# Weight roundings cut into eighths, and Wk used piece by piece at the start of a two-branch token mixer on Trainium2

## The chip, the cores and the metric

The kernel runs on the 8 NeuronCores of one Trainium2 chip. Each core works on two of the sixteen sequences, with all the weights, and no core talks to another. The metric is the device time of the slowest core, in microseconds (us). Engines are named as in the profile: PE is the matmul engine (PEld its weight load), DVE, ACT and POOL are the vector, scalar and GpSimd engines, SP the engine that issues most DMAs.

## The reference

```python
xn = _layernorm(x, axis=-1)                       # (16, 4096, 1024), no gain, no bias
# branch 1: linear attention, 16 heads of 64
q, k, v = split_heads(xn @ wq.T), split_heads(xn @ wk.T), split_heads(xn @ wv.T)
qf, kf = elu(q) + 1, elu(k) + 1
k_sum = sum(kf, axis=-2)                          # over the tokens
denom = sum(qf * k_sum, axis=-1) + 1e-6
kv = einsum('bhsd,bhse->bhde', kf, v)            # summed over the tokens s
att = ((qf @ kv) / denom) @ wo.T + bo
# branch 2: channel mix with a shift by one token
x_prev = xn shifted by one token, zero first
xr = mu_r * xn + (1 - mu_r) * x_prev
xk = mu_k * xn + (1 - mu_k) * x_prev
ffn = sigmoid(xr @ W_r) * (square(relu(xk @ W_k)) @ W_v)
return x + att + ffn
```

This is the reference written short. The shift stays within a sequence of 4096 tokens.

## The kernel before

**Two phases.** Phase 1 goes over the 64 token groups of 128 tokens (32 per sequence) and reduces each sequence to two things: the matrix M = sum over tokens of xn times kf (1024 by 1024), and the sum of kf. Because kv = kf times (xn Wv), the values are never computed: M is multiplied by Wv once per sequence (`kv_turned`, L230). Phase 2 goes over the 16 tiles of 512 tokens: q, the channel mix and the two output products. Phase 2 needs five more weights in bf16; phase 1 needs Wk and Wv.

**A group in phase 1.** SP loads 128 rows of x in float32 (`load_x`, L798, 512 KB, four buffers `x_tm`). DVE takes the moments (`sums` L392, `moments` L399), ACT turns the variance into a reciprocal root (`rstd`, L628 and L631), DVE writes the normalised group as bf16 (`apply`, L405, which frees the x buffer). PE transposes it (`x_transposes`, L182), ACT copies the transpose to SBUF (`x_evacuate`, L640), and every four groups SP stores it for phase 2 (L843). PE multiplies by each half of Wk, eight matmuls a half (`k_half`, L195); ACT does a Relu and an Exp (`k_exp`, L651 and L654), DVE combines (`k_feature`, L414), giving kf. POOL adds kf to the running sum (L768, L771).

**M blocks.** M is accumulated by chunks of groups: a first chunk of 4 groups, then mostly chunks of 8. For each chunk PE does 16 blocks (`m_block`, L206: eight columns of blocks for each half of kf), each over all groups of the chunk, and DVE adds each block to M in SBUF (`m_add`, L431 for the first chunk of a sequence, L434 else). The blocks of a chunk are spread behind the Wk halves of the next chunk's groups (`blocks_behind`). Two PSUM banks, 4 and 5, alternate for them, so a block waits for the add of the one but last.

**Order.** Every engine has a program written out by hand, run in order; semaphores tie them together. From group 4 on, one loop sets the order; groups 0 to 3 have their own listing in `tensor`, `vector` and `scalar`. There Wk comes in by four DMAs of 1 MB (`load_w`, L813), in a staging buffer (its second half lies in the room of Wv), and `w_cast` turns each into bf16, half on ACT (L621) and half on DVE (L386). 14 matmuls on zeros (L237) run ahead of the first transposes.

**Roundings.** POOL issues, between its additions, one DMA that reads Wv in float32 and writes it as bf16 to SBUF (L780, behind group 4), and one each for the five weights of phase 2, from float32 to bf16 inside HBM (L783, behind groups 10, 17, 24, 31 and 38); each reads 4 MB and writes 2 MB. SP loads the five rounded weights at the end of phase 1.

## Time and profile before

| | |
|---|---|
| median of 3 runs | 1646.87 us (1646.22 to 1747.63) |
| the profiled execution | 1659.21 us; span of its slowest core, 7: 1657.7 us |
| spans of its cores | 1635.0 to 1657.7 us |
| PE busy, core 7 | 1617.7 us (98%) |
| DVE, ACT, POOL busy | 1113.0, 733.5, 305.3 us |
| moved by DMA | 183.05 MB, mean 110 GB/s |

### The profile page before, as it was taken

How to read it: one execution, taken by the hardware profiler on the slowest of the kernel's cores; microseconds unless marked ns; L12 is line 12 of the kernel's file. 1: busy time of each engine (PE TensorE's matmuls, PEld its weight loads, DVE VectorE, ACT ScalarE, POOL GpSimd, SP SyncE). 2: the span in 40 equal slices, each digit the busy share in tenths (PEclk: the TensorE clock that was granted, in tenths of full speed). 3: DMA queues.
4: the chain of work that ended last, by engine and by line, in shares of the span. 5: the costliest groups of instructions: out<-in, count | busy, mean ns of one | idle time of the engine just before them, and what ended most of it. 6: DMA issues, size and time to landing. Idle time of an engine off the chain costs nothing.

```text
span 1657.7 us, 25730 instructions; the slowest of 8 cores (1635.0 to 1657.7 us)
## 1 busy us (share of the span) xinstructions
PE 1617.7 (98%) x7998; PEld 744.0 (45%) x7998; DVE 1113.0 (67%) x1627; ACT 733.5 (44%) x1247; POOL 305.3 (18%) x146
## 2 busy tenths in 40 slices
PE   6899799999999999999999999999999999999999
PEld 2344344544445444444444444444444444444444
DVE  4765556766657676686766768677686766768664
ACT  4565344555543634434344343454434344353440
POOL 1333222323230111020111201111110110201101
PEclk8999899999999999999999999999999999999999
DMA  7687574944334523323333323222322233322321
GB/s 242 150 150 133 129 140 96 187 128 125 103 128 168 157 100 93 98 85 94 103 91 89 95 81 115 81 90 92 93 96 86 91 93 106 97 84 92 93 75 70
DMA packets 85429, 183.05 MB, mean 110 GB/s; under 512 B 5424, under 2 KB 56624, under 8 KB 84016
## 3 DMA queue, kind: packets, MB, share of 16 engines
q1 hardware_dynamic: 82512, 168.82, 33.9%
q0 software_dynamic: 2784, 12.58, 6.1%
q8 instruction: 68, 1.11, 0.3%
q14 instruction: 65, 0.53, 0.1%
HBM read 141.53 MB, written 62.91 MB: 123 GB/s over the span
## 4 chain that ended last, share of the span: by engine, by line
PE 89%; DMA 6%; DVE 2%; ACT 1%; issue 1%; SPq 0%; DVEq 0%; ACTq 0%
PE B L278 13%; PE B L364 13%; PE B L350 13%; PE B L334 13%; PE B L295 13%; PE B L206 11%; PE B L195 10%; DMA x_tm<-x 5%; PE B L182 1%; DMA wst<-wk 1%; PE B L306 1%; DVE bnst L392 0%; PE B L230 0%; PE B L319 0%; DMA ae<-rec 0%
## 5 line engine op out<-in xcount | busy, mean ns | idle before, releaser
L790 POOL TENSOR_TENSOR xb<-xb,bo_bc 128x1024 f32<-128x1024 f32 x64 | 162.6, 2542 | 968.7 <-DMA xb<-x 919.0
L206 PE MATMUL B<-kf_tm,xn_tm 128*128 128x512 bf16 x1024 | 244.1, 383 | 20.0 <-DVE MT L434 11.2
L195 PE MATMUL B<-WT_wk,XF 128*128 128x512 bf16 x1024 | 247.1, 385 | 6.5 <-ACT XF L640 3.0
L350 PE MATMUL B<-WT_wvf,k_act 128*128 128x512 bf16 x1024 | 239.3, 379 | 0.0
L334 PE MATMUL B<-WT_wr,xr 128*128 128x512 bf16 x1024 | 239.3, 379 | 0.0
L295 PE MATMUL B<-xk,WT_wkf 128*128 128x512 bf16 x1024 | 227.4, 379 | 0.0
L743 ACT ACTIVATE th<-B 128x512 f32<-128x512 f32 x128 | 76.1, 595 | 335.9 <-PE B L334 236.9
L278 PE MATMUL B<-XF,WT_wq 128*128 128x512 bf16 x1024 | 224.1, 379 | 0.0
L771 POOL TENSOR_TENSOR ks<-ks,kf_tm 128x1024 f32<-128x1024 f32 x62 | 132.1, 2130 | 321.4 <-DVE kf_tm L414 321.4
L414 DVE SCALAR_TENSOR_TENSOR kf_tm<-B,ae 128x512 bf16<-128x512 f32 x128 | 88.0, 688 | 149.3 <-PE B L206 112.5
L714 ACT ACTIVATE ae<-ae 128x512 f32<-128x512 f32 x128 | 80.2, 630 | 197.6 <-DVE ae L567 197.6
L206 PEld LDWEIGHTS B<-kf_tm,xn_tm 128*128 128x128 bf16 x1024 | 100.3, 98 | 144.6 <-issue 27.7
L295 PEld LDWEIGHTS B<-xk,WT_wkf 128*128 128x128 bf16 x1024 | 99.1, 98 | 123.3 <-issue 5.9
L334 PEld LDWEIGHTS B<-WT_wr,xr 128*128 128x128 bf16 x1024 | 100.2, 98 | 120.8
L350 PEld LDWEIGHTS B<-WT_wvf,k_act 128*128 128x128 bf16 x1024 | 100.2, 98 | 120.8
L278 PEld LDWEIGHTS B<-XF,WT_wq 128*128 128x128 bf16 x1024 | 100.0, 98 | 120.1
L601 DVE SCALAR_TENSOR_TENSOR th<-th,B 128x512 f32<-128x512 f32 x128 | 87.6, 684 | 97.5 <-PE B L350 97.4
L195 PEld LDWEIGHTS B<-WT_wk,XF 128*128 128x128 bf16 x1024 | 98.4, 99 | 118.1 <-issue 16.3
L651 ACT ACTIVATE ae<-B 128x512 f32<-128x512 f32 x128 | 76.4, 597 | 150.4 <-PE B L195 150.4
L555 DVE TENSOR_TENSOR qm<-qm,ae 128x512 bf16<-128x512 bf16 x128 | 48.0, 437 | 129.3 <-DMA ae<-rec 129.3
L613 DVE TENSOR_TENSOR xb<-th,xb 128x512 f32<-128x512 f32 x128 | 122.7, 959 | 13.7 <-DVE th L608 0.5
L480 DVE SCALAR_TENSOR_TENSOR xk<-XF,omu,ae 128x512 bf16<-128x512 bf16 x128 | 126.7, 990 | 0.0
(71 smaller groups left out, 1715.9 us busy)
## 6 DMA issues: line engine op xcount, KB each, us to landing
x_tm<-x SPq DMA_DIRECT2D x64, 512.0 KB, 6.2
xb<-x SPq DMA_DIRECT2D x64, 512.0 KB, 3.6
y<-xb SPq DMA_DIRECT2D x63, 512.0 KB, 2.7
xnt<-XF SPq DMA_DIRECT2D x16, 1024.0 KB, 8.0
...
```

The lines of the kernel that those rows point to most:

```text
L195: m = pe.matmul(PS[n % 3][:, :], XF[q][:, c, ts], WT["wk"][:, c, HS[h]], start=(c == 0), stop=(c == NCH - 1))
L206: m = pe.matmul(PS[4 + mb % 2][:, :], xn_tm[xslot(gg)][:, j * 128:(j + 1) * 128], kf_tm[gg % 16][:, HS[h]], start=(gg == g0), stop=(gg == ...
L278: m = pe.matmul(PS[dc % 4][:, :], WT["wq"][:, c, dc * 128:(dc + 1) * 128], XF[q][:, c, 16:528], start=(c == 0), stop=(c == NCH - 1))
L295: m = pe.matmul(PS[4 + dc % 2][:, :], WT["wkf"][:, c, dc * 128:(dc + 1) * 128], xk[:, c, :], start=(c == 0), stop=(c == NCH - 1))
L334: m = pe.matmul(PS[par][:, :], xr[ti % 2][:, c, gs], WT["wr"][:, c, HS[par]], start=(c == 0), stop=(c == NCH - 1))
L350: m = pe.matmul(PS[2 + par][:, :], k_act[:, c, gs], WT["wvf"][:, c, HS[par]], start=(c == 0), stop=(c == NCH - 1))
L364: m = pe.matmul(PS[4 + par][:, :], qm[:, c, gs], PW[s][:, c, HS[par]], start=(c == 0), stop=(c == NCH - 1))
L414: dve.scalar_tensor_tensor(kf_tm[gg % 16][:, HS[h]], PS[n % 3][:, :], 0.0, eT[n % 2], ALU.max, ALU.add).then_inc(sem["dv_kf"], 1)
L480: dve.scalar_tensor_tensor(xk[:, c, :], XF[tj % 2][:, c, 15:527], omu[:, NCH + c:NCH + c + 1], prod, ALU.mult, ALU.add).then_inc(sem["dv_m ...
L613: dve.tensor_tensor(xb[ga % 3][:, HS[par]], th[par], xb[ga % 3][:, HS[par]], ALU.add).then_inc(sem["dv_y"], 1)
L771: gp.tensor_tensor(ks, ks, kf_tm[gg % 16], ALU.add).then_inc(sem["gp_ks"], 1)
L790: gp.tensor_tensor(xb[ga % 3], xb[ga % 3], bo_bc, ALU.add).then_inc(sem["gp_xb"], 1)
```

## The change

The opening loads x for all four groups first, then Wk in eight DMAs of 512 KB. ACT and DVE each cast one of the two 128-row chunks in a piece. PE no longer finishes a half of Wk for one group before the next: `k_piece(p, gg)` does the two matmuls of piece p for group gg, into one PSUM bank for each of the four groups (0, 1, 2 and 7), and goes through the pieces. The zero matmuls number 24, 6 and 2, around the first two transposes, and use bank 5. M blocks start after all four groups, four of them before group 4 and the rest one slot later than before. From group 4 on POOL issues an eighth of Wv behind each group (groups 4 to 11), and an eighth of a phase-2 weight behind each of the groups 12 to 51: 48 DMAs, each reading 512 KB and writing 256 KB, where there were 6.

```diff
+    def k_bank(n):
+        return (0, 1, 2, 7)[n % 4] if n < 2 * G0 else n % 3
+    def k_bank_user(n):
+        return n - 4 if n < 2 * G0 else 4 + n % 3 if n < 2 * G0 + 3 else n - 3
...
         if n == 0:
-            return (0, 0, 0) if h == 0 else (0, (0, 1, 2, 4)[gg], (1, 2, 4, 5)[gg])
+            return (0, 0, 0)
         if n == 1:
-            return (0, min(5 + i, 16), min(6 + i, 16))
+            return (0, min(4 + i, 16), min(5 + i, 16))
...
+        def k_piece(p, gg):
+            h, n = p // 4, job(gg, p // 4)
+            ts = slice(16 + gg * 128, 144 + gg * 128)
+            pe.wait_ge(sem["ac_wc"], p + 1)
+            pe.wait_ge(sem["dv_wc"], p + 1)
+            if p == 0:
+                pe.wait_ge(sem["ac_xt"], gg + 1)
+            if p == 4:
+                pe.wait_ge(sem["dv_kf"], k_bank_user(n) + 1)
+            for c in (2 * (p % 4), 2 * (p % 4) + 1):
+                m = pe.matmul(PS[k_bank(n)][:, :], XF[0][:, c, ts], WT["wk"][:, c, HS[h]],
+                              start=(c == 0), stop=(c == NCH - 1))
+            if p % 4 == 3:
+                m.then_inc(sem["pe_k"], 1)
...
+        zeros(24)
         x_transposes(0)
+        zeros(6)
         x_transposes(1)
-        k_half(0, 0)
...
+        zeros(2)
+        for p in range(2):
+            for gg in range(2):
+                k_piece(p, gg)
+        for gg in range(2, G0):
+            x_transposes(gg)
+        for gg in range(2, G0):
+            for p in range(2):
+                k_piece(p, gg)
+        for p in range(2, 8):
+            for gg in range(G0):
+                k_piece(p, gg)
+        m_blocks(0, 0, 2)
+        x_transposes(G0)
+        m_blocks(0, 2, 4)
...
             if gg == 4:
-                gp.wait_ge(sem["ac_wc"], 4)
-                gp.wait_ge(sem["dv_wc"], 4)
-                gp.dma_start(WT["wv"], w_h["wv"]).then_inc(sem["d_wv"], 16)
-            if gg in (10, 17, 24, 31, 38):
-                nm = P2W[(gg - 10) // 7]
-                gp.dma_start(wb_h[nm], w_h[nm].rearrange("p c n -> p (c n)"),
-                             max_dma_last_dim=8192).then_inc(sem["d_ws"], 16)
+                gp.wait_ge(sem["ac_wc"], 8)
+                gp.wait_ge(sem["dv_wc"], 8)
+            if 4 <= gg < 12:
+                gp.dma_start(WT["wv"][:, gg - 4, :], w_h["wv"][:, gg - 4, :]).then_inc(sem["d_wv"], 16)
+            if 12 <= gg < 52:
+                nm, c = P2W[(gg - 12) // 8], (gg - 12) % 8
+                gp.dma_start(wb_h[nm][:, c * C:(c + 1) * C], w_h[nm][:, c, :]).then_inc(sem["d_ws"], 16)
```

**PE at the opening.** kvT are the zero matmuls, `ident_sb,xn_tm` a transpose (xn_tm_97 to _100 are groups 0 to 3, _101 group 4), `WT_wk,XF` the Wk product, `kf_tm,xn_tm` an M block's four matmuls. Before, from the start to the first M block:

```order
L237 MATMUL B<-kvT_48 128x512 x14
L182 MATMUL B<-ident_sb,xn_tm_97 128x128 x8
L182 MATMUL B<-ident_sb,xn_tm_98 128x128 x8
L195 MATMUL B<-WT_wk,XF_45 128x512 x8
L182 MATMUL B<-ident_sb,xn_tm_99 128x128 x8
L195 MATMUL B<-WT_wk,XF_45 128x512 x8
L182 MATMUL B<-ident_sb,xn_tm_100 128x128 x8
L195 MATMUL B<-WT_wk,XF_45 128x512 x24
L206 MATMUL B<-kf_tm_77,xn_tm_97 128x512
L206 MATMUL B<-kf_tm_78,xn_tm_98 128x512
L206 MATMUL B<-kf_tm_79,xn_tm_99 128x512
L206 MATMUL B<-kf_tm_80,xn_tm_100 128x512
```

Now, to the end of the second M block:

```order
L258 MATMUL B<-kvT_48 128x512 x24
L190 MATMUL B<-ident_sb,xn_tm_97 128x128 x8
L258 MATMUL B<-kvT_48 128x512 x6
L190 MATMUL B<-ident_sb,xn_tm_98 128x128 x8
L258 MATMUL B<-kvT_48 128x512 x2
L214 MATMUL B<-WT_wk,XF_45 128x512 x8
L190 MATMUL B<-ident_sb,xn_tm_99 128x128 x8
L190 MATMUL B<-ident_sb,xn_tm_100 128x128 x8
L214 MATMUL B<-WT_wk,XF_45 128x512 x56
L226 MATMUL B<-kf_tm_77,xn_tm_97 128x512
L226 MATMUL B<-kf_tm_78,xn_tm_98 128x512
L226 MATMUL B<-kf_tm_79,xn_tm_99 128x512
```

All 64 Wk matmuls of the four groups (8 and 56) now stand ahead of the first M block; before there were 40 ahead of it, and 24 stood among five blocks.

**ACT at the opening**, from the last copy of a transpose of the four groups. `XF` is such a copy, `WT_wk<-` a cast, `ae<-B` and `ae<-ae` the Relu and Exp of one half of kf. Before:

```order
L640 ACTIVATE XF_45<-B 128x8x128
L621 ACTIVATE WT_wk<-WT_wv 128x2x512
L651 ACTIVATE ae<-B 128x512
L654 ACTIVATE ae<-ae 128x512
L621 ACTIVATE WT_wk<-WT_wv 128x2x512
L651 ACTIVATE ae<-B 128x512
L654 ACTIVATE ae<-ae 128x512
```

Now:

```order
L675 ACTIVATE XF_45<-B 128x8x128
L656 ACTIVATE WT_wk<-wst_117 128x512
L686 ACTIVATE ae<-B 128x512
L689 ACTIVATE ae<-ae 128x512
L656 ACTIVATE WT_wk<-WT_wv 128x512
L686 ACTIVATE ae<-B 128x512
L689 ACTIVATE ae<-ae 128x512
L656 ACTIVATE WT_wk<-WT_wv 128x512
L686 ACTIVATE ae<-B 128x512
L689 ACTIVATE ae<-ae 128x512
L656 ACTIVATE WT_wk<-WT_wv 128x512
L686 ACTIVATE ae<-B 128x512
```

Each of the four Relu and Exp pairs of the first half of Wk now has a cast of the second half behind it, of half the length of those before; before, only the last two had one.

**POOL**, around the first rounding. `ks<-ks,kf_tm` is the running sum of one group. Before:

```order
L771 TENSOR_TENSOR ks<-ks,kf_tm_80 128x1024
L771 TENSOR_TENSOR ks<-ks,kf_tm_81 128x1024
L780 DMA WT_wv<-wv 128x8192
L771 TENSOR_TENSOR ks<-ks,kf_tm_82 128x1024
L771 TENSOR_TENSOR ks<-ks,kf_tm_83 128x1024
L771 TENSOR_TENSOR ks<-ks,kf_tm_84 128x1024
L771 TENSOR_TENSOR ks<-ks,kf_tm_85 128x1024
L771 TENSOR_TENSOR ks<-ks,kf_tm_86 128x1024
L771 TENSOR_TENSOR ks<-ks,kf_tm_87 128x1024
L783 DMA wq_b<-wq 512x2048
```

Now:

```order
L810 TENSOR_TENSOR ks<-ks,kf_tm_80 128x1024
L810 TENSOR_TENSOR ks<-ks,kf_tm_81 128x1024
L820 DMA WT_wv<-wv 128x1024
L810 TENSOR_TENSOR ks<-ks,kf_tm_82 128x1024
L820 DMA WT_wv<-wv 128x1024
L810 TENSOR_TENSOR ks<-ks,kf_tm_83 128x1024
L820 DMA WT_wv<-wv 128x1024
L810 TENSOR_TENSOR ks<-ks,kf_tm_84 128x1024
L820 DMA WT_wv<-wv 128x1024
L810 TENSOR_TENSOR ks<-ks,kf_tm_85 128x1024
```

The one DMA of Wv (128x8192) is now eight of 128x1024, with one addition between two of them, and the eighths of Wq follow at once from group 12.

## Rows read from the trace of the kernel before

**Rows 1.** The page: part 2 (slices of 41 us) and part 4 (the chain of waits).

```profile
PE   6899799999999999999999999999999999999999
...
DMA  7687574944334523323333323222322233322321
...
PE B L278 13%; PE B L364 13%; PE B L350 13%; PE B L334 13%; PE B L295 13%; PE B L206 11%; PE B L195 10%; DMA x_tm<-x 5%; PE B L182 1%; DMA wst<-wk 1%; PE B L306 1%; DVE bnst L392 0%; PE B L230 0%; PE B L319 0%; DMA ae<-rec 0%
```

**Rows 2.** Spans and granted clock of the cores.

```profile
core 1: 1635.0 us, clock 0.997
...
core 7: 1657.7 us, clock 0.992
```

**Rows 3.** First matmul of phase 2 (line L278), core 1, then core 7: count, duration, first start.

```profile
L278 PE MATMUL B<-XF,WT_wq x64: 376/379/379, 504.3 to 521.6; 128*128 128x512 bf16 x64
...
L278 PE MATMUL B<-XF,WT_wq x64: 377/379/379, 525.8 to 543.2; 128*128 128x512 bf16 x64
```

**Rows 4.** PE's waits, core 1, 51 to 530 us: us in total, times, longest.

```profile
PE B L206 <- DVE MT L431: 2.1, 1, 2.1
PE B L195 <- ACT XF L640: 1.2, 2, 0.7
```

**Rows 5.** The chain in order of time, core 7: start us, us, what.

```profile
57.42 18.48 DMA x_tm<-x
...
144.60 28.59 DMA x_tm<-x
```

**Rows 6.** Busy time by stretch, core 7: stretch, length, engines, then granted clock, DMA share, GB/s.

```profile
14.00:23.00 9.00, 5.99 (x20) 2.42 (x21) 4.48 (x9) 4.20 (x8) 0.00 (x0) 0.50 0.98 332
...
170.00:180.00 10.00, 4.69 (x12) 1.65 (x13) 6.46 (x12) 0.50 (x2) 2.04 (x1) 0.53 0.53 163
400.00:450.00 50.00, 50.00 (x269) 24.16 (x268) 31.53 (x56) 26.32 (x49) 14.55 (x7) 1.00 0.38 117
```

**Rows 7.** DMA issues of the page: count, size of each, us from issue to landing.

```profile
x_tm<-x SPq DMA_DIRECT2D x64, 512.0 KB, 6.2
...
wq_b<-wq POOLq DMA_DIRECT2D x1, 2048.0 KB, 32.8
```

**Rows 8.** The opening of core 7 in order of time: start us, us, engine, line, what.

```profile
3.61 4.71 PE L237 MATMUL B<-kvT 128*128 128x512 bf16 x14 [3.61 <-POOL km L759]
...
10.85 0.61 PE L182 MATMUL B<-ident_sb,xn_tm 128*128 128x128 bf16 x8 [2.53 <-DVE xn_tm L405]
...
11.80 1.06 ACT L621 ACTIVATE WT_wk<-wst 128x1024 bf16<-128x1024 f32 x1 [1.12 <-DMA wst<-wk]
...
13.38 1.29 DVE L392 BATCH_NORM_STATS2 bnst<-x_tm 128x6 f32<-128x512 f32 x2 [0.88 <-DMA x_tm<-x]
...
14.17 1.87 PE L195 MATMUL B<-WT_wk,XF 128*128 128x512 bf16 x4 [1.82 <-ACT XF L640]
...
17.57 1.06 ACT L621 ACTIVATE WT_wk<-wst 128x1024 bf16<-128x1024 f32 x1 [2.88 <-DMA wst<-wk]
...
19.22 0.81 DVE L405 TENSOR_SCALAR xn_tm<-x_tm,mv,rsd 128x1024 bf16<-128x1024 f32 x1 [0.94 <-ACT rsd L631]
...
27.66 0.59 ACT L651 ACTIVATE ae<-B 128x512 f32<-128x512 f32 x1
28.34 0.63 ACT L654 ACTIVATE ae<-ae 128x512 f32<-128x512 f32 x1
28.87 1.04 ACT L621 ACTIVATE WT_wk<-WT_wv 128x1024 bf16<-128x1024 f32 x1
29.07 0.69 DVE L414 SCALAR_TENSOR_TENSOR kf_tm<-B,ae 128x512 bf16<-128x512 f32 x1 [1.78 <-ACT ae L654]
...
36.59 0.68 DVE L431 COPY MT<-B 128x512 f32<-128x512 f32 x1
```

**Rows 9.** PE at group 5's first Wk product, core 1, then core 7.

```profile
51.27 1.89 PE L195 MATMUL B<-WT_wk,XF 128*128 128x512 bf16 x8
...
51.81 1.89 PE L195 MATMUL B<-WT_wk,XF 128*128 128x512 bf16 x8
```

More of the change, by code:

```diff
@@ L235, in tensor, with zeros @@
         pe.wait_ge(sem["gp_init"], 1)
-        for i in range(14):
-            pe.matmul(PS[7][:, :], kvT[0][:, 0:128], kvT[0][:, 0:512], start=True, stop=True)
+        def zeros(count):
+            for i in range(count):
+                pe.matmul(PS[5][:, :], kvT[0][:, 0:128], kvT[0][:, 0:512], start=True, stop=True)
+        zeros(24)
         pe.wait_ge(sem["d_id"], 16)
         x_transposes(0)
+        zeros(6)
         x_transposes(1)
-        k_half(0, 0)
-        x_transposes(2)
-        k_half(1, 0)
-        x_transposes(3)
-        k_half(2, 0)
-        k_half(3, 0)
-        for gg in range(G0):
-            k_half(gg, 1)
-            if gg == 2:
-                x_transposes(G0)
-            m_blocks(*blocks_behind(gg, 1))
+        zeros(2)
[13 more added lines that the diff above has]
+        m_blocks(0, 2, 4)
         for gg in range(G0, NGG):
@@ L384, in w_cast @@
             dve.wait_ge(sem["d_w%d" % i], 16)
-            cs = slice(4 * (i % 2) + 2, 4 * (i % 2) + 4)
-            dve.tensor_copy(WT["wk"][:, cs, HS[i // 2]],
-                            wst[i // 2][:, cs, :]).then_inc(sem["dv_wc"], 1)
+            c = 2 * (i % 4) + 1
+            dve.tensor_copy(WT["wk"][:, c, HS[i // 4]],
+                            wst[i // 4][:, c, :]).then_inc(sem["dv_wc"], 1)
         def sums(gg):
@@ L413, in k_feature @@
                 dve.wait_ge(sem["gp_ks"], gg - 15)
-            dve.scalar_tensor_tensor(kf_tm[gg % 16][:, HS[h]], PS[n % 3][:, :], 0.0, eT[n % 2],
+            dve.scalar_tensor_tensor(kf_tm[gg % 16][:, HS[h]], PS[k_bank(n)][:, :], 0.0, eT[n % 2],
                                      ALU.max, ALU.add).then_inc(sem["dv_kf"], 1)
@@ L422, in m_add @@
                 if n == LAST[0]:
[L423 removed]
+                    dve.wait_ge(sem["ac_wc"], 8)
                 else:
@@ L489, in vector @@
         apply(0)
-        apply(1)
-        w_cast(0)
         sums(2)
         moments(2)
+        apply(1)
+        sums(3)
+        w_cast(0)
+        moments(3)
+        apply(2)
         w_cast(1)
-        apply(2)
-        sums(3)
-        moments(3)
+        apply(3)
+        w_cast(2)
+        w_cast(3)
         k_feature(0, 0)
-        apply(3)
+        w_cast(4)
         k_feature(1, 0)
-        w_cast(2)
+        w_cast(5)
         k_feature(2, 0)
-        w_cast(3)
+        w_cast(6)
         k_feature(3, 0)
+        w_cast(7)
         sums(4)
         moments(4)
+        apply(4)
         k_feature(0, 1)
-        m_adds(*blocks_behind(0, 1))
-        apply(4)
+        sums(5)
         k_feature(1, 1)
-        m_adds(*blocks_behind(1, 1))
-        sums(5)
         moments(5)
+        m_add(0, 0)
         k_feature(2, 1)
-        m_adds(*blocks_behind(2, 1))
         apply(5)
+        m_add(0, 1)
+        k_feature(3, 1)
         sums(6)
+        m_add(0, 2)
         moments(6)
+        m_add(0, 3)
         dve.wait_ge(sem["d_mu"], 16)
@@ L619, in w_cast @@
             act.wait_ge(sem["d_w%d" % i], 16)
-            cs = slice(4 * (i % 2), 4 * (i % 2) + 2)
-            act.activation(WT["wk"][:, cs, HS[i // 2]],
-                           wst[i // 2][:, cs, :], AF.Identity).then_inc(sem["ac_wc"], 1)
+            c = 2 * (i % 4)
+            act.activation(WT["wk"][:, c, HS[i // 4]],
+                           wst[i // 4][:, c, :], AF.Identity).then_inc(sem["ac_wc"], 1)
         def rstd(gg):
@@ L650, in k_exp @@
                 act.wait_ge(sem["dv_kf"], n - 1)
-            act.activation(aT[n % 2], PS[n % 3][:, :], AF.Relu,
+            act.activation(aT[n % 2], PS[k_bank(n)][:, :], AF.Relu,
                            scale=-1.0).then_inc(sem["ac_krl"], 1)
@@ L670, in scalar @@
         rstd(1)
+        x_evacuate(0)
+        rstd(2)
+        x_evacuate(1)
         w_cast(0)
-        x_evacuate(0)
-        x_evacuate(1)
+        rstd(3)
         w_cast(1)
-        rstd(2)
+        x_evacuate(2)
+        w_cast(2)
+        x_evacuate(3)
+        w_cast(3)
         k_exp(0, 0)
-        x_evacuate(2)
-        rstd(3)
+        w_cast(4)
         k_exp(1, 0)
-        x_evacuate(3)
-        w_cast(2)
+        w_cast(5)
         k_exp(2, 0)
-        w_cast(3)
+        w_cast(6)
         k_exp(3, 0)
+        w_cast(7)
         rstd(4)
@@ L811, in load_w @@
         def load_w(i):
-            cs = slice(4 * (i % 2), 4 * (i % 2) + 4)
-            sp.dma_start(wst[i // 2][:, cs, :],
-                         w_h["wk"][i // 2, :, cs, :]).then_inc(sem["d_w%d" % i], 16)
+            cs = slice(2 * (i % 4), 2 * (i % 4) + 2)
+            sp.dma_start(wst[i // 4][:, cs, :],
+                         w_h["wk"][i // 4, :, cs, :]).then_inc(sem["d_w%d" % i], 16)
         def load_p2w(nm):
@@ L818, in load_p2w @@
                          wb_h[nm]).then_inc(sem["d_" + nm], 16)
-        load_x(0)
-        load_x(1)
-        load_w(0)
-        load_x(2)
-        load_w(1)
-        load_x(3)
-        load_w(2)
-        load_w(3)
+        for gg in range(4):
+            load_x(gg)
+        for i in range(8):
+            load_w(i)
         sp.dma_start(mu, mu_h).then_inc(sem["d_mu"], 16)
```

17 lines of the change are left out of this document (6 added, 11 removed), and 1 row of the table SEM_NAMES.

## The prediction

> **What bounds the kernel now.** I read the page's slices first [rows 1]. PE is busy nine tenths or more in nearly every slice; the exceptions all lie in the first eight (the first third of the span, phase 1), where the DMA engines are busiest. The chain of waits runs through PE and, for 5% of the span, through loads of x. So only phase 1 has time to give. The two cores in [rows 2] tell how much: core 1 took 1635.0 us and core 7 1657.7. In [rows 3] phase 2 starts at 504.3 on the one and at 525.8 on the other. Phase 2 is the same on both (1635.0 - 504.3 = 1130.7; 1657.7 - 525.8 = 1131.9): the whole difference arose in phase 1.
>
> Where in phase 1? The two cores begin group 5's first Wk product at 51.27 and 51.81 us [rows 9], half a microsecond apart. From there core 1 needed 504.3 - 51.27 = 453.0 us, with 2.1 + 1.2 us of waits of PE and a few tenths that stand in no row here [rows 4]; without them about 449.1, which I take as PE's own work. Core 7 needed 525.8 - 51.81 = 474.0, so it lost 24.9 us behind the opening. [rows 5] show where: loads of x that landed 18.48 and 28.59 us after issue, against a median of 6.2 [rows 7], one soon after the rounding of Wv and one in the rounding of Wkf. After the second, PE was busy only 4.69 of 10 us and its clock fell to 0.53 [rows 6]. One rounding takes up to 32.8 us [rows 7], while four x buffers cover at most four groups.
>
> The opening itself ends, by my count, when group 5's first Wk product starts. All that PE does before it is 10 halves of Wk, 6 transposes and 7 M blocks: at 1.73, 0.45 and 0.86 us (each the step from one such start to the next), 26 us. It starts at 51.8, so half of the opening is waiting.
>
> **The change part by part.**
>
> *The roundings.* Total bytes stay. Without a rounding the DMA engines are 0.38 busy between 400 and 450 us [rows 6]; a group of phase 1 there is four times eight matmuls at 0.216 and a transpose, 7.35 us, so x and the transposes' store need 0.38 x 7.35 = 2.8 us of the engines a group. The whole-weight DMA took at most 32.8 us, other transfers in between included, so an eighth takes at most 4.1. Together 6.9 of 7.35 at worst; a load of x waits for one eighth, 4 us, instead of 29, against a lead of four groups, over 20. In groups 4 to 11 a group lasts only some 5.6 us (M blocks half as long), but the x load beside Wv's rounding took 18.48 [rows 5]: 2.3 an eighth, and 2.3 + 2.8 = 5.1 fits as well, narrowly. So I count the late loads as gone and leave 2.0 us of waits in phase 1 behind the opening: the 1.2 on ACT, which have nothing to do with DMA, and 0.8 for the rest. The issues cost POOL 0.6 to 0.7 us each, 48 of them over 370 us on an engine that is 18% busy: nothing on the path. SP waits for all 40 eighths only at group 60, and the last is issued near group 51, eight groups earlier: nothing.
>
> The Trainium skill speaks against small pieces ("DMA: Bandwidth & Descriptors", Bandwidth, Measured): batch DMAs to 1 MiB or more for 75% of peak. Its table has 341 GB/s at 1 MB and 138 at 64 KB; if 256 KB moved at some 250, an estimate between these, an eighth would cost 4.1 x 341/250 = 5.6 us and the sum would come out some 43 us higher, near 1681. No row here shows an eighth by itself, so the trace cannot yet say.
>
> *The opening, DMA side.* Before, the fourth 512 KB portion (end of the first Wk load) was used at 11.80 and the seventh at 17.57 [rows 8]: 1.92 us a portion. Now x of group 2 is third and x of group 3 fourth (10 and 11.8 us), the Wk pieces land at 13.7, 15.6, 17.6, 19.5 and so on to 27.2.
>
> *Up to the first kf.* DVE's two sums take 1.29 together, an apply 0.81, so apply(3) ends at 17.0. PE runs zeros to about 10.5, the transposes of groups 0 and 1, and pieces 0 and 1 for both from 15.7 to 17.7; then transposes 2 and 3. Now ACT is the one awaited: its program has copy 2 (1.0), cast 2 (half of 1.06), copy 3, cast 3 in a row from 18.4, so piece 3 is cast at 21.3. PE then has 14 matmuls to the end of K(0, first half): 24.2 us.
>
> *From there, a new chain.* ACT has a Relu (next start 0.68 later), an Exp (0.53 later) and a cast of 0.53 for each group [rows 8], 1.74 us. kf of group 3 is ready at 24.2 + 3 x 1.74 + 1.3 + 0.8 = 31.5. The second half's piece 4 of group 3 needs that group's PSUM bank, and pieces 5 to 7 of all groups are queued behind it on PE. So 26 matmuls start only at 31.6. At 0.216 each they take 5.6 us. PE was nearly idle for 6 us ahead of them; before, after a like stretch, it ran four matmuls in 1.87 us, and the granted clock was 0.50 from 14 to 23 us [rows 6, 8]. The zeros show the price of starting so: 14 took 4.71 instead of 3.0 [rows 8]. I add 2.0: Wk is done at 39.2.
>
> *The adds.* DVE then works through kf (0.69), sums (1.29), adds (0.68) and apply in program order; kf of group 2 waits for ACT until 44.4, the second M add comes at 46.7, the fourth at 50.3. M blocks 2 and 3 wait for the first and second add, so group 4's first product starts at 47.7, M block 4 waits for the third add (49.4), and with a block, a transpose, a product and a block (0.9 + 0.45 + 1.73 + 0.86) group 5's first product starts at 53.4. One block fewer is done by then (0.86), so the opening is 53.4 + 0.9 - 51.8 = 2.4 us later than before. If the clock holds it is 0.4. The ends for this term: -6 (ACT and DVE never hold PE, all done behind the last piece at 27.2) and +5 (clock at 0.50 from 14 us on, the first kf 3.3 us later).
>
> **The sum**, for the profiled execution: 53.4 + 0.9 + 449.1 + 2.0 + 1131.9 = 1637.3 us of span, and 1.5 around it as before (1659.21 - 1657.7): 1638.8. The median of the runs before is 1646.87, 12.3 below their profiled execution; since phase 2 leaves no room, that too can only be a smaller loss to late loads. A run without them should come out near the same 1638. I forecast 1638 us, 0.5% faster than the median. A measurement of this kernel tells about 2% from no change.
>
> **The rivals.**
>
> *The late loads stay* on some core (chance 0.22). The slowest of eight cores counts, and with a rounding under way in 48 groups instead of six stretches each load of x meets one. For it: core 1 and core 7 ran one program and one lost 25 us, the other 4. Against it: the spare DMA time above. If half of the runs' loss stays (1646.87 - 1638 + 2.4, halved: 6), the time is 1644; if all stays, 1646.87 + 2.4 = 1649.
>
> *The opening gains* (0.18): the x groups and casts finish as they land, ACT's casts run ahead of the first Relu, and the clock holds. Then group 5 starts near 47 and the time is 1632. For it: before, PE waited half of the opening; against it: the bank wait of piece 4 above.
>
> *The eighths saturate the DMA engines* (0.04), slower than before. A group has 7.35 us and needs 2.8 for x and stores; from 4.5 us an eighth on, each further microsecond costs 40 us over groups 12 to 51. At 5.5 us it is 40 more, 1678. The 4.1 from [rows 7] speaks against it, and so does that x only needs its own part while eighths pile up.
>
> The forecast has 0.56. The range 1630 to 1652 takes in the second rival's 1632, the first's 1649 and the ends of the opening's term; the third lies outside. Over 2% faster would need 1614, below what phase 2 and PE's own work leave: 0.01. Slower by over 2% is the third rival: 0.04. Within 2%: 0.95.
>
> **What would show each step.** Phase 2's first matmul within 2 us of 505 on all cores; spans of the cores within 5 us of each other; no x load over 12 us after issue between 60 and 430 us; DMA share between 100 and 400 us near 0.6 in each stretch rather than 1.0 and 0.3 in turn. In the opening: a wait of PE for kf_tm of some 1.5 us before each group's piece 4, the first M block at 39, group 5's first product at 53. The prediction is wrong if core spans still differ by 20 us, or if group 5 starts before 48 or after 57.

## The result

The changed kernel takes **1645.09 us** (median of 13 runs) against 1647.76 us for the kernel before, measured beside it (13 runs). The ratio is 0.9983, with a 95% interval of 0.9975 to 0.9991. So it is faster by a clear but very small step, 0.2%, where I had forecast 1638 us and 0.5%. The profiled execution took 1646.21 us, with a span of 1644.7 us on its slowest core; my sum for that span was 1637.3. Of the 9 us by which I wanted the kernel to be faster, about three quarters are missing, and the rest of this document is about where they went. In two of the 13 runs of the changed kernel one die had a granted clock of 0.81 and took 1978 us; such runs count in the medians and not in the ratios.

### The profile page after: what moved, and what is told of

Read it like the earlier page. It is cut to its first block, busy times and chain, and to the rows that moved or that the text cites. A ratio compares the mean times of both kernels' runs of the same rounds, so it can differ in the third digit from the quotient of the medians.

```text
span 1644.7 us, 25879 instructions; the slowest of 8 cores (1638.1 to 1644.7 us)
## 1 busy us (share of the span) xinstructions
PE 1619.3 (98%) x8016; PEld 745.5 (45%) x8016; DVE 1113.2 (68%) x1631; ACT 734.0 (45%) x1251; POOL 323.9 (20%) x188
## 4 chain that ended last, share of the span: by engine, by line
PE 94%; DVE 2%; DMA 2%; issue 1%; ACT 1%; SPq 0%; DVEq 0%; ACTq 0%
PE B L306 13%; PE B L226 13%; PE B L392 13%; PE B L378 13%; PE B L362 13%; PE B L199 13%; PE B L323 12%; PE B L190 2%; DMA ae<-rec 1%; PE B L214 1%; DVE B L619 1%; DVE qm L590 1%; PE B L334 1%; PE B L250 0%; PE B L347 0%
## 5 line engine op out<-in xcount | busy, mean ns | idle before, releaser
L829 POOL TENSOR_TENSOR xb<-xb,bo_bc 128x1024 f32<-128x1024 f32 x64 | 160.5, 2508 | 976.1 <-DMA xb<-x 926.0
L199 PE MATMUL B<-WT_wk,XF 128*128 128x512 bf16 x960 | 228.5, 381 | 1.0 <-ACT XF L675 1.0
L590 DVE TENSOR_TENSOR qm<-qm,ae 128x512 bf16<-128x512 bf16 x128 | 52.2, 470 | 136.4 <-DMA ae<-rec 136.4
L199 PEld LDWEIGHTS B<-WT_wk,XF 128*128 128x128 bf16 x960 | 91.7, 98 | 101.9 <-issue 4.2
L696 ACT ACTIVATE ae<-XF,mu_sb 128x512 f32<-128x512 bf16 x128 | 91.3, 714 | 77.4 <-DVE qm L590 64.0
## 6 DMA issues: line engine op xcount, KB each, us to landing
wst<-wk SPq DMA_DIRECT2D x4, 512.0 KB, 11.5
```

Of the source, the lines that this page charges most:

```text
L199: m = pe.matmul(PS[k_bank(n)][:, :], XF[q][:, c, ts], WT["wk"][:, c, HS[h]], start=(c == 0), stop=(c == NCH - 1))
L696: act.activation(pr, XF[tj % 2][:, c, 16:528], AF.Identity, scale=mu[:, c:c + 1]).then_inc(sem["ac_ar"], 1)
L829: gp.tensor_tensor(xb[ga % 3], xb[ga % 3], bo_bc, ALU.add).then_inc(sem["gp_xb"], 1)
```

## The profile after

The page of the changed kernel, slices and the chain of waits, to be laid beside [rows 1]:

```profile
PE   7999999999999999999999999999999999999998
...
DMA  7586656865345332333223322332332233322321
...
PE 94%; DVE 2%; DMA 2%; issue 1%; ACT 1%; SPq 0%; DVEq 0%; ACTq 0%
PE B L306 13%; PE B L226 13%; PE B L392 13%; PE B L378 13%; PE B L362 13%; PE B L199 13%; PE B L323 12%; PE B L190 2%; DMA ae<-rec 1%; PE B L214 1%; DVE B L619 1%; DVE qm L590 1%; PE B L334 1%; PE B L250 0%; PE B L347 0%
```

The slices 2 and 5, which were 8 and 7, are at 9 like the rest, and the loads of x have left the chain. But three entries are larger or new: the broadcast `ae<-rec` (0% before, now 1%), `DVE B L619` and `DVE qm L590` (now 1% each). The broadcast and the multiply belong to phase 2, of which I had said that it does not change, and they lead to the loss.

Spans of all eight cores, then the first matmul of phase 2 on core 4, the slowest, to be laid beside [rows 2] and [rows 3]:

```profile
core 0: 1638.1 us, clock 0.996
core 1: 1641.2 us, clock 0.997
core 2: 1639.8 us, clock 0.996
core 3: 1641.7 us, clock 0.997
core 4: 1644.7 us, clock 0.994
core 5: 1639.8 us, clock 0.996
core 6: 1638.9 us, clock 0.996
core 7: 1641.1 us, clock 0.995
```
```profile
L306 PE MATMUL B<-XF,WT_wq x64: 376/379/379, 506.7 to 524.1; 128*128 128x512 bf16 x64
```

Phase 2 begins between 506.0 and 507.0 us on all eight cores; before it began between 504.3 and 525.8. The spans should then lie within 1 us of each other. They lie 6.6 us apart, and on core 4 phase 2 took 1644.7 - 506.7 = 1138.0 us. Over the cores its length is 1131.9, 1134.7, 1133.3, 1134.7, 1138.0, 1132.8, 1132.9 and 1134.4 us; before it was 1130.3 to 1131.9.

PE's waits on core 4, first from 60 to 506 us (beside [rows 4]), then behind that (engine, line, what was waited for: us in total, times, longest):

```profile
PE B L199 <- ACT XF L675: 1.0, 2, 0.5
```
```profile
PE B L392 <- DVE qm L590: 5.2, 3, 2.1
```

Behind the opening phase 1 has 1.0 us of waits left, and none on a load. Phase 2 has three waits that add up to 5.2 us. L392 is the product of the attention with `WT_wk` (which then holds another weight), L590 the multiply by which DVE normalises the attention's numerator `qm` with the reciprocal denominator that a DMA has broadcast into `ae`. The other cores wait there too: 1.2, 3.8, 2.5, 3.6, 1.5, 2.2 and 3.4 us (cores 0 to 3 and 5 to 7). The price in phase 2 is larger than these waits, since after the second of them (in the tenth tile) PE ran nine matmuls at a lower clock, in 3.69 us instead of the 2.10 that nine took behind the first:

```profile
1185.67 3.69 PE L392 MATMUL B<-WT_wv,qm 128*128 128x512 bf16 x9 [2.10 <-DVE qm L590]
```

## Where phase 2 loses: one multiply that waits for POOL

Two tiles of the changed kernel on core 4, around the normalising multiplies, in order of time. The tile at 754 us is a good one:

```profile
754.42 1.43 DVE L590 TENSOR_TENSOR qm<-qm,ae 128x512 bf16<-128x512 bf16 x4 [8.21 <-DMA ae<-rec]
756.53 1.43 DVE L590 TENSOR_TENSOR qm<-qm,ae 128x512 bf16<-128x512 bf16 x4 [0.69 <-DMA ae<-rec]
757.82 2.37 POOL L829 TENSOR_TENSOR xb<-xb,bo_bc 128x1024 f32<-128x1024 f32 x1 [32.63 <-DMA xb<-x]
...
758.26 3.62 PE L392 MATMUL B<-WT_wk,qm 128*128 128x512 bf16 x16
```

The one at 823 us is the fifth tile of phase 2:

```profile
823.18 1.43 DVE L590 TENSOR_TENSOR qm<-qm,ae 128x512 bf16<-128x512 bf16 x4 [7.25 <-DMA ae<-rec]
827.34 3.58 DVE L590 TENSOR_TENSOR qm<-qm,ae 128x512 bf16<-128x512 bf16 x4 [2.74 <-DMA ae<-rec]
...
828.23 2.41 POOL L829 TENSOR_TENSOR xb<-xb,bo_bc 128x1024 f32<-128x1024 f32 x1 [32.66 <-DMA xb<-x]
...
831.07 2.10 PE L392 MATMUL B<-WT_wk,qm 128*128 128x512 bf16 x9 [1.41 <-DVE qm L590]
```

In the good tile the second four multiplies take 1.43 us, and POOL's addition of the output bias to the residual (L829) begins 1.29 us behind the first of them, when all four have begun. In the bad tile it begins 0.89 us behind, and the four take 3.58. The single instructions of that tile (minimum, median and maximum in ns, first and last start):

```profile
L590 DVE TENSOR_TENSOR qm<-qm,ae x8: 417/419/2566, 823.2 to 828.4; 128x512 bf16<-128x512 bf16 x8
```

Seven of the eight multiplies take 0.42 us, and one takes 2.57: the last, which started at 828.4 and ended at 831.0, while POOL's addition ran from 828.23 to 830.64. The one multiply stood still until POOL was through. That is what the Trainium skill states ("SBUF — State Buffer", SBUF: two separate sides): a GpSimd instruction that reads SBUF and a VectorE instruction with two SBUF inputs share one pair of ports as an exclusive lock, and the later one blocks for the whole of the other's instruction. The trace agrees: 0.3 us after POOL's end the multiply is done, and in the 71 slow tiles of all traces it is 0.28 to 0.62 us.

The tiles of all eight cores give the boundary. In the second half of each tile I took the time from DVE's first multiply to POOL's start. Wherever POOL started 0.57 to 0.98 us behind it, in seven kernels, the four took 3.6 us; from 0.99 us on, 1.43. The fourth multiply begins 1.01 us behind the first, so this is, but for 0.03 us, the question whether POOL gets in before it. In three of the slow tiles POOL was earlier still, and the third multiply was the one that stood.

So every tile runs a race between two DMAs: the second half of the broadcast `ae<-rec` releases DVE, and the first load `xb<-x`, issued right behind the broadcasts, releases POOL. The kernel before lost it in 4 of its 128 tiles, the changed one in 21 of 128, and among them on all eight cores the fifth and the sixteenth tile.

## The opening after

PE on core 4 from 24 to 58 us, in order of time, beside [rows 8] and [rows 9]:

```profile
27.80 0.59 PE L214 MATMUL B<-WT_wk,XF 128*128 128x512 bf16 x2 [0.62 <-DVE kf_tm L442]
29.83 1.01 PE L214 MATMUL B<-WT_wk,XF 128*128 128x512 bf16 x2 [1.44 <-DVE kf_tm L442]
31.56 7.56 PE L214 MATMUL B<-WT_wk,XF 128*128 128x512 bf16 x26 [0.71 <-DVE kf_tm L442]
38.95 1.89 PE L226 MATMUL B<-kf_tm,xn_tm 128*128 128x512 bf16 x8
...
42.74 1.02 PE L226 MATMUL B<-kf_tm,xn_tm 128*128 128x512 bf16 x4 [1.45 <-DVE MT L459]
46.35 1.86 PE L226 MATMUL B<-kf_tm,xn_tm 128*128 128x512 bf16 x4 [2.59 <-DVE MT L459]
48.02 3.62 PE L199 MATMUL B<-WT_wk,XF 128*128 128x512 bf16 x8
51.43 1.45 PE L226 MATMUL B<-kf_tm,xn_tm 128*128 128x512 bf16 x4
52.71 0.61 PE L190 MATMUL B<-ident_sb,xn_tm 128*128 128x128 bf16 x8
...
55.75 1.89 PE L199 MATMUL B<-WT_wk,XF 128*128 128x512 bf16 x8
```

The same core by stretch (columns as in [rows 6]):

```profile
24.00:32.00 8.00, 3.65 (x13) 0.87 (x12) 4.36 (x9) 6.46 (x12) 0.00 (x0) 0.77 1.02 370
32.00:36.00 4.00, 4.00 (x13) 1.51 (x12) 1.96 (x4) 0.50 (x2) 0.00 (x0) 0.60 0.29 88
...
40.00:44.00 4.00, 2.31 (x16) 1.05 (x14) 2.59 (x6) 2.18 (x6) 2.91 (x2) 1.00 0.00 0
44.00:48.00 4.00, 1.65 (x4) 0.58 (x5) 3.70 (x6) 2.12 (x4) 3.02 (x3) 0.68 0.28 100
48.00:52.00 4.00, 4.00 (x11) 1.47 (x10) 3.29 (x8) 0.66 (x3) 1.86 (x1) 0.50 0.08 31
```

My chain stands there in its main times: the 26 matmuls from 31.56 (31.6 predicted), the clock at 0.77 and 0.60 around them, M blocks from 38.95 (39), the wait for the second addition to M, group 4's first product at 48.02 (47.7). The waits for kf ahead of piece 4 were 0.62, 1.44 and 0.71 us, where I had some 1.5 each. But the clock falls a second time. PE was busy 2.31 and 1.65 us of two stretches of 4 us, waiting for DVE's additions, and then had 0.50: group 4's first product took 3.62 us instead of 1.89 (2.5 to 3.6 over the cores). Group 5's first product starts at 55.75, not at 53.4 (55.04 to 56.09 over the cores).

## The experiments

Three sets of four kernels were run, each set beside the kernel before on the same chip. All ratios are to the kernel before.

### First set: the two parts, and the race

**The eighths alone**, in the kernel before; its opening stays.

```diff
-                gp.dma_start(WT["wv"], w_h["wv"]).then_inc(sem["d_wv"], 16)
-            if gg in (10, 17, 24, 31, 38):
...
+            if 4 <= gg < 12:
+                gp.dma_start(WT["wv"][:, gg - 4, :], w_h["wv"][:, gg - 4, :]).then_inc(sem["d_wv"], 16)
+            if 12 <= gg < 52:
+                nm, c = P2W[(gg - 12) // 8], (gg - 12) % 8
+                gp.dma_start(wb_h[nm][:, c * C:(c + 1) * C], w_h[nm][:, c, :]).then_inc(sem["d_ws"], 16)
```

> The opening of before with the roundings in eighths. Theory A (the eighths end the late x loads in phase 1; the cores then run in step, and in phase 2 the broadcasts of the denominators from all cores meet, land later and make PE wait before the attention product; the new opening costs about 4 us): phase 2 starts at 502 to 504 us on all cores, lasts 1131 to 1138 us as in the changed kernel, and the time is 1640 to 1642, 3 to 5 us below the changed kernel. Rival B (the waits in phase 2 come from the new opening, for instance from the moments at which it leaves the engines): phase 2 lasts 1130.5 on all cores and the time is near 1636. Rival C (the opening costs nothing): same time as the changed kernel, 1645.

Measured: 1637.0 us, ratio 0.9924 (0.9901 to 0.9947). Phase 2 begins at 500.6 to 503.5 us and takes 1130.3 to 1131.1 us on seven cores. On core 3 it takes 1133.7, with three lost races and this wait:

```profile
PE B L364 <- DVE qm L555: 2.8, 2, 1.4
```

That is rival B, and theory A falls: the cores start phase 2 within 3 us of each other, and PE waits for DVE's multiplies on core 3 alone. Its interval lies wholly below that of the whole change. **The eighths by themselves gain 0.8%, some four times what they gain together with the new opening.**

**The opening alone**: the changed kernel with the six whole roundings.

```diff
-            if 4 <= gg < 12:
-                gp.dma_start(WT["wv"][:, gg - 4, :], w_h["wv"][:, gg - 4, :]).then_inc(sem["d_wv"], 16)
...
+                gp.dma_start(WT["wv"], w_h["wv"]).then_inc(sem["d_wv"], 16)
+            if gg in (10, 17, 24, 31, 38):
+                nm = P2W[(gg - 10) // 7]
```

> The new opening with whole roundings. Theory A: x loads land late again, by different amounts on different cores; phase 2 starts between 508 and 530 us, the cores are out of step, so phase 2 lasts 1130.3 to 1132 us on each, and the time is 1648 to 1652, up to 4 us above before. Rival B: phase 2 waits as in the changed kernel though the cores are out of step. Rival C: same as before, 1647.

Measured: 1656.15 us, ratio 1.0036 (1.0019 to 1.0053): slower than the kernel before. The late loads are back; the chain of waits on core 4 (start, us, what):

```profile
62.13 18.13 DMA x_tm<-x
150.41 24.50 DMA x_tm<-x
```

Phase 2 begins at 507.3 to 521.7 us, so the cores are 14.4 us apart (21.5 before). Still 16 of the 128 tiles lose the race, the fifth and the sixteenth on every core, as rival B has it. Whether the cores run in step is therefore not what decides it, and the roundings are not either: it comes with the new opening.

**The load of xb later**: in the changed kernel SP issues the first load of xb in a tile only when both halves of the broadcast have landed.

```diff
+                if ga % GPT == 0:
+                    sp.wait_ge(sem["d_rb1"], 32 * (ti + 1))
```

> The changed kernel; SP holds the first load of the residual x in each tile until the broadcasts have landed. Theory A, with the place named: the load shares the DMA engines with the broadcasts, and its landing starts a POOL addition that slows DVE's normalising. Without it the broadcasts land about 2 us earlier, PE does not wait, phase 2 lasts 1130.5 to 1131.5 us on all cores and the time is 1638.5 to 1640 (ratio to before 0.994 to 0.995). If the broadcasts are late because of other cores alone, the waits stay at 1 to 5 us and the time at 1644.

Measured: 1639.37 us, ratio 0.994 (0.9919 to 0.9962), 5.7 us below the changed kernel. No core has a wait of PE in phase 2, no multiply of the 128 tiles is slow, and phase 2 takes 1130.4 to 1130.5 us on every core. The fifth tile of core 4 now:

```profile
824.58 1.43 DVE L590 TENSOR_TENSOR qm<-qm,ae 128x512 bf16<-128x512 bf16 x4 [1.92 <-DMA ae<-rec]
...
828.57 2.36 POOL L829 TENSOR_TENSOR xb<-xb,bo_bc 128x1024 f32<-128x1024 f32 x1 [35.14 <-DMA xb<-x]
```

POOL begins 3.99 us behind DVE. This shows that the issue of this load right behind the broadcasts is the cause, but since it moves a DMA too, it does not yet part POOL from the DMA.

**Four cores**: the changed kernel on cores 0, 2, 4 and 6 alone; the sequences of the other four are not computed.

```diff
-    for k in range(n):
+    for k in range(4):
...
-    res = run_bass_kernel_spmd(nc, in_maps, core_ids=list(range(n)))
+    res = run_bass_kernel_spmd(nc, in_maps, core_ids=[0, 2, 4, 6])
```

> The changed kernel on four of the eight cores (0, 2, 4, 6); the sequences of the others are not computed. Theory A (contention between cores in step): with half of the cores silent the broadcasts land sooner, by 1 us or more, PE waits for nothing in phase 2 and it lasts 1130.3 to 1131 us; eighths land faster too. Rival D (the collision is inside one core, between its own transfers and its POOL addition): the same 1132 to 1138 us as with eight cores.

Measured: 1642.97 us; phase 2 takes 1131.8 to 1132.5 us, with waits of 1.1 to 1.8 us. 9 of 64 tiles lose the race, the sixteenth on all four cores and the fifth on three. The waits are shorter than on most of eight cores, but they don't go, as rival D has it. Traffic of the neighbours is not the cause; whether it adds to the waits, one trace of each doesn't tell.

### Second set: POOL itself, and the opening

**POOL held**: the changed kernel, with loads and DMAs untouched; POOL's addition for the third group of each four waits until DVE's multiplies are done.

```diff
+            if ga % 4 == 2:
+                gp.wait_ge(sem["dv_qn"], NCH * (ga // 4 + 1))
```

> The changed kernel; only POOL's addition on the first x rows loaded in a tile waits until DVE has normalised q. In the traces so far the four multiplies of the second half take 3.6 us instead of 1.4 where POOL's addition starts less than 1.0 us behind the first of them. Theory E (that collision of POOL with DVE inside one core is the whole price of phase 2): no multiply group over 1.5 us, PE's waits before the attention product under 0.5 us a core in sum, phase 2 1130.4 to 1131 us, time 1639 to 1640.5. Theory A (broadcasts late through contention between cores in step): waits of 1 us and more stay in the tiles whose broadcasts land last, phase 2 up to 1133 us, time near 1642.

Measured: 1640.51 us, ratio 0.9935 (0.9918 to 0.9952). Phase 2 takes 1130.4 to 1131.2 us, and no multiply of 128 tiles is slow. The fifth tile of core 4:

```profile
826.51 1.43 DVE L590 TENSOR_TENSOR qm<-qm,ae 128x512 bf16<-128x512 bf16 x4 [2.54 <-DMA ae<-rec]
...
828.09 2.36 POOL L831 TENSOR_TENSOR xb<-xb,bo_bc 128x1024 f32<-128x1024 f32 x1 [32.78 <-DVE qm L590]
```

The broadcast is as late here as in the bad tile above (2.54 us of idle time, 2.74 there); only POOL's start differs, and the four multiplies take 1.43 us. **That parts the two: POOL's addition costs the time, not the DMA.** It is theory E, with its forecast of 1639 to 1640.5 us.

**More banks for Wk**: the second half of Wk gets four PSUM banks of its own, so that piece 4 waits for no kf; with the xb load held as above.

```diff
-        return (0, 1, 2, 7)[n % 4] if n < 2 * G0 else n % 3
+        return (0, 1, 2, 7, 4, 5, 3, 6)[n] if n < 2 * G0 else n % 3
...
-            if p == 4:
-                pe.wait_ge(sem["dv_kf"], k_bank_user(n) + 1)
```

> The changed kernel with the x load held as in the earlier run, and four PSUM banks of their own (4, 5, 3, 6) for the second half of Wk in the opening, so piece 4 waits for no kf. My opening chain says that this wait costs most: Wk is done behind the last cast, near 33 us instead of 39, group 5's first Wk product starts near 48 instead of 55.7, phase 2 at 499 to 501, time 1632 to 1634. Rival: DVE's queue of sums, features and adds holds the opening anyway; then phase 2 starts at 504 to 506 and the time is 1637 to 1639.

Measured: 1636.11 us, ratio 0.9905 (0.9886 to 0.9924), phase 2 from 502.1 to 504.2 and 1130.3 to 1130.4 long. Group 5's first product starts at 51.82 us on core 4, level with the old opening. PE now waits elsewhere: 2.46 us for kf ahead of the first M block, 1.52 ahead of group 4's transposes, and its clock is 0.50 from 40 to 44 us. This lies between my theory (group 5 near 48, 1632 to 1634 us) and the rival (1637 to 1639): phase 2 begins 3.8 us sooner on the mean of the cores than with the held load alone. So the bank wait that I had found was worth removing, but what it gives is the loss of the new opening and no more.

**The old opening with the xb load held**: the kernel before with the eighths and the two lines of the hold.

> The opening of before, eighths, and the x load of each tile held until the broadcasts have landed. Theory E: phase 2 1130.4 us on all cores, start at 500.6 to 503.5 as with the eighths alone, time 1633.5 to 1635.5, 2 us below the eighths alone (one core there lost 3.3 us in phase 2). Against the changed kernel with the same hold (1639.4) the difference of 4 to 5 us is the price of the new opening. If the new opening costs nothing it comes out at 1639.

Measured: 1635.24 us, ratio 0.9903 (0.9884 to 0.9922). Phase 2 begins at 501.3 to 504.4, and takes 1130.3 to 1130.5 us. The mean start is 502.6 here and 501.7 with the eighths alone, though the two have the same opening: a measure of how far two traces differ.

**Fewer zeros**: the changed kernel with 14 zero matmuls instead of 24, 6 and 2, as many as before, against the guess that the number of PE's instructions ahead of a tile decides which tiles are bad.

```diff
-        zeros(24)
+        zeros(14)
...
-        zeros(6)
...
-        zeros(2)
```

> The changed kernel with 14 zero matmuls ahead of the first transposes and none behind them. In the changed kernel, with either form of the roundings, DVE's multiplies are slow in the fifth and the sixteenth tile on all cores; I suspect that fetches of instructions, which move with the number of instructions ahead, set how close POOL's addition follows. Then 18 instructions fewer on PE move the slow tiles elsewhere or away, and phase 2 is shorter or longer by a few us. If it is another thing, the fifth and sixteenth tiles stay slow. For the opening: without the zeros PE's clock is at half speed from 14 to 23 us as before, the first kf is up to 3 us later, and group 5 starts at 57 to 59 us.

Measured: 1647.66 us, ratio 0.9965 (0.9937 to 0.9994). Phase 2 takes 1132.0 to 1138.2 us, and 17 of 128 tiles lose, the sixteenth on all cores and the fifth on six. The guess falls. Phase 2 begins at 507.6 to 509.7 us, 2 us later than with all zeros, so these do their work in the opening.

### Third set: the clock, and the number of loads

**Zeros in the waits of the new opening**, with the xb load held. `zeros` got the bank as an argument.

```diff
+                if p == 4:
+                    zeros((4, 2, 5, 3)[gg])
...
-        m_blocks(0, 2, 4)
+        zeros(6, 6)
+        m_blocks(0, 2, 3)
+        zeros(10, 6)
+        m_blocks(0, 3, 4)
```

> The kernel after with two edits: the first load of xb in each tile waits for both broadcasts (as in the run with that edit alone, 1639.4 us, phase 2 from 505.2 to 507.4), and PE runs matmuls on zeros in its waits of the opening: 4, 2, 5 and 3 ahead of the four groups' piece 4, 6 ahead of M block 2 and 10 ahead of M block 3. Theory (the granted clock falls twice in the opening, at 32 and at 44 us, because PE idles ahead of it, and that is what the opening costs beyond my 2.4 us): the granted clock stays near 1.00 from 24 to 52 us, the first products of group 5 start near 52 to 53 instead of 55.7, phase 2 at 502 to 504, time about 1636. Rival (what holds the opening back is the chain of ACT and DVE, and PE would wait anyway): the clock stays up but phase 2 still starts at 505 or later, time 1638 to 1640.

Measured: 1635.42 us, ratio 0.9917 (0.9904 to 0.993). Phase 2 begins at 502.2 to 504.6 us, on the mean of the cores 3.1 us sooner than with the held load alone. Core 4 by stretch:

```profile
32.00:36.00 4.00, 3.62 (x17) 1.69 (x18) 2.78 (x6) 0.50 (x2) 0.00 (x0) 1.00 0.72 256
...
44.00:48.00 4.00, 3.57 (x18) 1.39 (x17) 3.89 (x8) 1.16 (x3) 3.73 (x2) 1.00 0.37 129
48.00:52.00 4.00, 3.95 (x25) 2.09 (x26) 3.90 (x8) 3.23 (x6) 0.90 (x1) 1.00 0.01 2
```

and the two groups of matmuls that had run slowly, with group 5's first product:

```profile
32.38 5.77 PE L214 MATMUL B<-WT_wk,XF 128*128 128x512 bf16 x26 [0.48 <-DVE kf_tm L447]
...
46.25 1.89 PE L199 MATMUL B<-WT_wk,XF 128*128 128x512 bf16 x8
...
51.88 1.89 PE L199 MATMUL B<-WT_wk,XF 128*128 128x512 bf16 x8
```

From 24 to 52 us the clock stays at 1.00, on all eight cores. The 26 matmuls take 5.77 us instead of 7.56, and the next product 1.89 instead of 3.62. Group 5 starts 3.9 us sooner, at 51.88 instead of 55.75. **Most of the new opening's loss was the clock**: phase 2 begins at 503.5 on the mean of the cores with it held up, 506.6 without, and at 501.7 and 502.6 in the two kernels with the old opening. The 1 to 2 us that remain are little more than the 0.9 between those two.

**Wk by eight loads in the old opening**, with the eighths: does the number of DMAs that SP has issued decide which tiles are bad?

```diff
-            cs = slice(4 * (i % 2), 4 * (i % 2) + 4)
...
+            for j in (2 * i, 2 * i + 1):
+                cs = slice(2 * (j % 4), 2 * (j % 4) + 2)
+                sp.dma_start(wst[j // 4][:, cs, :],
+                             w_h["wk"][j // 4, :, cs, :]).then_inc(sem["d_w%d" % j], 16)
```

> The kernel before with the eighths (phase 2 then took 1130.3 to 1131.1 us on seven cores and 1133.7 on one), and Wk loaded by eight DMAs of 512 KB instead of four of 1 MB; everything else of the old opening stays. If the number of DMAs that SP has issued ahead of phase 2 decides in which tiles POOL's addition meets DVE's four multiplies, the fifth and sixteenth tiles are now slow (3.6 us instead of 1.4) on nearly all cores, as in the kernel after, and phase 2 takes 1131.8 to 1138 us. If it is something else in the new opening, slow tiles stay as rare as in the run with the eighths alone, and phase 2 takes 1130.3 to 1131.5 us on most cores.

Measured: 1636.21 us (two runs), ratio 0.9919 (0.9898 to 0.994). One tile of 128 loses the race (the second, on core 7); phase 2 takes 1130.3 to 1130.4 us on seven cores. The guess falls.

**The old opening with more zeros**: the kernel of 1635.24 us with 24 zero matmuls ahead of the first transposes, 6 behind the second ones and 11 within the first half of Wk.

```diff
+                if gg == 0 and h == 0 and c == 4:
+                    for i in range(11):
+                        pe.matmul(PS[5][:, :], kvT[0][:, 0:128], kvT[0][:, 0:512],
+                                  start=True, stop=True)
...
-        for i in range(14):
...
+        zeros(24)
...
+        zeros(6)
```

> The old opening with the eighths and the held xb load (1635.2 us, phase 2 from 501.3 to 504.4) with more matmuls on zeros: 24 instead of 14 ahead of the first transposes, 6 behind the second group's transposes, and 11 in the wait within the first group's first half of Wk. Theory (the clock at 0.50 from 14 to 23 us costs in the old opening too): the granted clock is near 1.00 through the opening, phase 2 starts at 499.5 to 502, time about 1633. Rival (PE waits there for the Wk portions whatever its clock): phase 2 starts at 501 to 504 as without them, time about 1635.

Measured: 1634.21 us, ratio 0.9907 (0.9892 to 0.9921). Phase 2 begins at 500.2 to 502.3 us, 1.3 us sooner on the mean of the cores. The granted clock from 14 to 23 us is 1.00 instead of 0.50. That is nearly the theory's range (499.5 to 502), but the 1.3 us are little more than two traces of one opening differ by (0.9), and the median is only 1.0 us lower. The gain is likely and not shown.

**More banks with zeros**: the kernel with more banks, and 10, 3 and 8 zero matmuls around the first M blocks.

```diff
-        m_blocks(0, 0, 2)
+        pe.wait_ge(sem["dv_kf"], 4)
+        zeros(10, 7)
+        m_blocks(0, 0, 1)
+        zeros(3, 7)
+        m_blocks(0, 1, 2)
+        zeros(8, 7)
```

> The new opening with four more banks for the second half of Wk, so that piece 4 waits for no kf, with the eighths and the held xb load (1636.1 us, phase 2 from 502.1 to 504.2), and matmuls on zeros in PE's waits around the first M blocks. Theory (a clock fall between the first M blocks costs 1 to 2 us there too): phase 2 starts at 500.5 to 503, time 1634 to 1635, level with the best version of the old opening. Rival: start and time as without them, 1636.

Measured: 1635.56 us, ratio 0.9917 (0.9902 to 0.9931), phase 2 from 501.7 to 502.6 us. All spans lie between 1632.1 and 1633.0. The clock is 1.00 throughout the opening, but phase 2 begins only 0.6 us sooner on the mean than without the zeros, and the medians (1635.56 and 1636.11) can't be told apart.

### What the experiments add up to

| kernel | median, us | ratio to before | phase 2 begins | phase 2 takes |
|---|---|---|---|---|
| the whole change | 1645.09 | 0.9983 | 506.0 to 507.0 | 1131.9 to 1138.0 |
| eighths alone | 1637.0 | 0.9924 | 500.6 to 503.5 | 1130.3 to 1133.7 |
| opening alone | 1656.15 | 1.0036 | 507.3 to 521.7 | 1131.1 to 1132.6 |
| change, xb load held | 1639.37 | 0.994 | 505.2 to 507.4 | 1130.4 to 1130.5 |
| the same, zeros in the waits | 1635.42 | 0.9917 | 502.2 to 504.6 | 1130.3 to 1130.5 |
| eighths, old opening, xb load held | 1635.24 | 0.9903 | 501.3 to 504.4 | 1130.3 to 1130.5 |
| the same, more zeros | 1634.21 | 0.9907 | 500.2 to 502.3 | 1130.4 |

Step by step, the race is worth 5.7 us (1645.1 to 1639.4) and the clock in the opening 4.0 (to 1635.4). That ends where the old opening with the race cured is, 1635.2, whose clock still was 0.50 to 0.57 from 14 to 23 us. The kernel before took 1650.28, 1655.41 and 1648.93 us beside the three sets, so times of different sets agree to no better than a few us, and the starts of phase 2 carry the argument better than the medians. The last line beats both kernels, by about 0.9% and 0.7%, and keeps the old opening. The kernels near 1635 are too close to rank.

## Why the prediction was wrong

**The roundings: right in what they give, not in every figure.** Loads of x have left the chain, their median landing is 5.3 to 6.0 us between 60 and 430 us, and 1.0 us of waits is left where I kept 2.0. But the slowest of these loads took 12.2 to 16.3 us on the eight cores (20 to 29 before), where I had called any over 12 a sign against me; the four x buffers covered them. With the old opening, which the same steps would have put at 51.8 + 449.1 + 2.0 = 502.9, phase 2 began at 500.6 to 503.5. An eighth landed a median 3.9 to 5.9 us after issue on core 4, and at most 11.5 to 12.3 over the cores, so my "at most 4.1" does not hold for the landing. What the DMA engines spent on it is less: they were busy 0.67 to 0.73 of the time from 100 to 400 us, against 0.38 without roundings, so at 7.35 us a group an eighth cost an estimated 2.1 to 2.6 us of them. The Trainium skill's advice to batch DMAs to 1 MiB ("DMA: Bandwidth & Descriptors", Bandwidth, Measured), from which I had priced an eighth at 5.6 us and the kernel at some 1681, did not decide here: pieces of 256 KB made this kernel 0.8% faster. The rivals "late loads stay" and "eighths saturate" are out. The measured 1645 us is next to the 1644 that the first of them has for half of the loss, but by chance: phase 2 began within 1.0 us on all cores, and the time was lost behind that.

**The opening: right in its mechanism, mis-sized.** I had 2.4 us more than before; it came to some 4.5 to 5, and the rival by which it gains is out. The step that failed is the sentence that lets group 4's product run for 1.73 us from 47.7. I had priced the first fall of the clock, at 2.0 us (it came to 7.56 - 5.6, the same), from PE's idle time ahead of the 26 matmuls. Then I wrote down two more waits, for the second and the fourth addition to M, and did not ask of them what I had asked of the first. Group 5's first product came 2.35 us late: 0.3 of it from the later start of group 4's product, and some 2.1 from this product and the M block behind it at the lower clock, which took 3.41 and 1.28 us from start to start instead of 1.73 and 0.9. One microsecond of this came back, in fewer waits behind the opening.

**Phase 2: the step that failed.** I put 1131.9 us into the sum and said that phase 2 leaves no room. It took up to 1138.0, 6.1 us more, and this is most of the miss: 2.35 - 1.05 + 6.1 = 7.4 = 1644.7 - 1637.3. Core 1 and core 7 differed by 1.2 us in that very subtraction, 1130.7 against 1131.9, and I took it for noise. It was the mechanism: core 7 of the kernel before lost the race in its tenth tile. With the load of xb held all cores take 1130.3 to 1130.5, so 1.2 us was far above the scatter. PE's waits in phase 2 on core 7 of the kernel before would have named the line:

```profile
PE B L364 <- DVE qm L555: 1.3, 1, 1.3
```

Even so, one such wait in a core would not have told that the new opening multiplies them.

**The time of the median.** Without the failed term the forecast would have been near the truth: with the race cured the changed kernel takes 1639.4 where I said 1638, the remainder being the opening's second fall.

**What stays open.** I can't say why the new opening makes the fifth and the sixteenth tile lose the race on nearly all cores, where the old one loses 1 to 4 of 128. It is not the roundings or the cores being in step (the opening alone loses 16), nor the neighbours' traffic alone (four cores still lose 9 of 64), nor the number of zero matmuls (17), nor the number of loads of Wk (1). The instruction streams of the other engines, and where they stand in memory, were not varied. Both repairs work without knowing it.
